# Attention heads on two row halves in turn, a new order of the engines' steps, bf16 one-hots on VectorE and 71 expert tiles

## The edit

- In the first attention the products of the two row halves alternate, and each set of four groups is split into two pairs. The order of the stages changes on TensorE, ScalarE and VectorE.
- The top-2 of the router reads the scores from PSUM, and the copies of its results into per-tile arrays are gone.
- In the route stage the one-hots are made from bf16 operands in a layout with the token index innermost, against two tables that GpSimd fills once in the first stage; GpSimd's product moves to VectorE. The integer steps behind it are regrouped.
- 71 expert tiles instead of 72. The experts' results lie token by token in memory, so that one partition reads one stretch.
- The last combination works on eight tiles at once and adds the two results before the weight.

```diff
-NT = TOPK * B + E
+NT = TOPK * B + E - 1
+M = TOPK * B
...
+                g.wait_ge(s_c, 32)
+                g.tensor_copy(tile_of[:], cf[:, CF_J:CF_J + NT].unsqueeze(2).broadcast_to([P, NT, HB]))
+                g.tensor_copy(row_of[:], cf[:, CF_IOTA:CF_IOTA + P].unsqueeze(2).broadcast_to([P, P, HB]))
...
             v.wait_ge(o["score_mm"], i + 1)
-            v.tensor_copy(o["sc"][:], o["ps"][:, P:P + E]).then_inc(o["score_read"], 1)
+            v.max(topv[:, i, :], o["ps"][:, P:P + E]).then_inc(o["rt_step"], 1)
             yield
-            wait(v, o["score_read"], i + 1)
-            ch = Chain(v, o["rt_step"], i, 4)
-            yield from ch.step(v.max(o["mx8"][:], o["sc"][:]))
-            yield from ch.step(v.max_index(o["ix8"][:], o["mx8"][:], o["sc"][:]))
-            yield from ch.step(v.tensor_copy(topv[:, bass.ds(i, 1), :].rearrange("p a c -> p (a c)"), o["mx8"][:, 0:2]))
-            yield from ch.step(v.tensor_copy(topi[:, bass.ds(i, 1), :].rearrange("p a c -> p (a c)"), o["ix8"][:, 0:2]))
-            ch.end()
+            v.wait_ge(o["rt_step"], i + 1)
+            v.max_index(topi8[:, i, :], topv[:, i, :], o["ps"][:, P:P + E]).then_inc(o["score_read"], 1)
...
-                skewed(B, [[(0, maxima), (2, query), (-6, dve_top(v, o)), (3, norm1), (-3, attended)], (-4, norm2)])
+                skewed(B, [(0, lambda i, k, h: maxima(0, i, k)), [(3, norm1), (-6, dve_top(v, o))],
+                           [(0, max_parts), (2, query), (-3, attended)], (-4, norm2)])
...
-                skewed(B, [(1, lambda i, k, h: operand(0, i, k)), (-1, exps), (1, lambda i, k, h: operand(1, i, k)),
-                                (-5, act_xnT(act, o)), (-2, weighted), (0, max_rows)], slots=4)
+                skewed(B, [(1, lambda i, k, h: operand(0, i, k)), (-1, max_rows), (1, lambda i, k, h: operand(1, i, k)),
+                           (-1, lambda i, k, h: exps(0, i, k)), (-5, act_xnT(act, o)), (-1, lambda i, k, h: exps(1, i, k)),
+                           (-2, weighted)], slots=4)
...
+                upper = [slice(HR * r, HR * r + HR) for r in range(2)]
+                def first(pair, i, k):
+                    if pair == 0:
+                        pe.wait_ge(s["qk_ready"], 2 * i + 2)
+                        pe.wait_ge(s["mask_ready"], i + 1)
+                    for r in range(2):
+                        wait(pe, s["max_done"], 4 * i + 2 * pair + r - 1)
+                        mm(p1[r][:].rearrange("p (t k) -> p t k", t=4), identb,
                            mb[:, bass.ds(i, 1), :].broadcast_to([P, 4, P]), start=True, stop=True)
+                    for t in range(4):
+                        for r in range(2):
+                            last = mm(p1[r][:, t * P:(t + 1) * P], qT[upper[r], k, 4 * pair + t, :],
+                                      kT[upper[r], k, 4 * pair + t, :], start=False, stop=True, skip_group_check=True)
+                            if t == 3:
+                                last.then_inc(s["s1_done"], 1)
...
+                def second(pair, i, k):
+                    if pair == 0:
+                        pe.wait_ge(s["mT_ready"], i + 1)
+                    for r in range(2):
+                        wait(pe, s["exp_done"], 4 * i + 2 * pair + r - 1)
+                        mm(p2[r][:].rearrange("p (t k) -> p t k", t=4), mb[:, bass.ds(i, 1), :].rearrange("p a k -> p (a k)"),
                            identb4, start=True, stop=True)
+                    for t in range(4):
+                        j = 4 * pair + t
+                        for r in range(2):
+                            mm(p2[r][:, t * P:(t + 1) * P], kT[upper[r], k, j, :], qT[upper[r], k, j, :],
+                               start=False, stop=False, skip_group_check=True)
+                        for r in range(2):
+                            last = mm(p2[r][:, t * P:(t + 1) * P], cb[upper[r], CB_SELM + j:CB_SELM + j + 1].broadcast_to([HR, P]),
+                                      mT[upper[r], k % 2, :], start=False, stop=True, skip_group_check=True)
+                            if t == 3:
+                                last.then_inc(s["s2_done"], 1)
...
-                skewed(B, [(-6, pe_score(pe, o, 0)), (-3, turn_out), (1, lambda i, k, h: turn(0, i, k)), (0, first),
-                               (-1, second), (1, lambda i, k, h: turn(1, i, k)), (-5, pe_xnT(pe, o)), (-2, weigh),
-                               (0, turn_m)], slots=4)
+                skewed(B, [(1, lambda i, k, h: turn(0, i, k)), (-6, pe_score(pe, o, 0)), (-3, turn_out),
+                           (0, lambda i, k, h: first(0, i, k)), (-1, turn_m), (1, lambda i, k, h: turn(1, i, k)),
+                           (-1, lambda i, k, h: second(0, i, k)), (0, lambda i, k, h: first(1, i, k)), (-5, pe_xnT(pe, o)),
+                           (-1, lambda i, k, h: second(1, i, k)), (-2, weigh)], slots=4)
...
-                        tt(ohhi, hf[:, ms].unsqueeze(2).broadcast_to([P, H, NT]), jb.unsqueeze(1).broadcast_to([P, H, NT]),
-                           ALU.is_equal).then_inc(s_hi, 1)
-                        tt(ohlo, lf[:, ms].unsqueeze(2).broadcast_to([P, H, P]),
-                           cf[:, CF_IOTA:CF_IOTA + P].unsqueeze(1).broadcast_to([P, H, P]), ALU.is_equal).then_inc(s_lo, 1)
+                        tt(ohhi, hf[:, ms].unsqueeze(1).broadcast_to([P, NT, HB]), tile_of[:], ALU.is_equal).then_inc(s_hi, 1)
+                        tt(ohlo, lf[:, ms].unsqueeze(1).broadcast_to([P, P, HB]), row_of[:], ALU.is_equal).then_inc(s_lo, 1)
+                        v.wait_ge(s_hi, part + 1)
+                        tt(rhs2[:, part % 2, 0], ohhi, cb[:, CB_T + part * HB:CB_T + (part + 1) * HB].unsqueeze(1).broadcast_to([P, NT, HB]),
+                           ALU.mult).then_inc(s_rhs, 1)
...
-                            last = nc.tensor.matmul(pi[:, 0:2 * NT], ohlo2[:, part % 2, m, :], rhs2[:, part % 2, m].rearrange("p a j -> p (a j)"),
+                            last = nc.tensor.matmul(pi[:, 0:2 * NT].rearrange("p (a j) -> p a j", a=2), ohlo2[:, part % 2, :, m], rhs2[:, part % 2, :, :, m],
...
-                        sp.dma_start(yg[:, b:b + per // 2].rearrange("p b n d -> p (b n) d"),
-                                     y_d[1][at:at + per // 2 * TOPK * P, :].rearrange("(m p) d -> p m d", p=P)).then_inc(s_g[c], 16)
+                        sp.dma_start(yg[:, b:b + per // 2].rearrange("p b n d -> p (b n d)"),
+                                     y_d[1][NT * P:, :].rearrange("(p m) d -> p (m d)", m=M)[:, b * TOPK * P:(b + per // 2) * TOPK * P]).then_inc(s_g[c], 16)
...
+                    v.tensor_tensor(yg[:, bs, 0, :], yg[:, bs, 0, :], yg[:, bs, 1, :], ALU.add).then_inc(s_st, 1)
+                    v.wait_ge(s_st, c + 1)
+                    v.scalar_tensor_tensor(xo[:, bs, :], yg[:, bs, 0, :], wt[:, 0, 0:1], xs[:, bs, :], ALU.mult, ALU.add).then_inc(s_x, 1)
```

More of the change, by code:

```diff
@@ L27 @@
 BIG = 1e9
-CF_ID, CF_UPI, CF_IOTA, CF_P, CF_E, CF_THR, CF_J, CF_U, CF_W = 0, 128, 256, 384, 385, 641, 897, 969, 1041
+CF_ID, CF_UPI, CF_IOTA, CF_P, CF_E, CF_THR, CF_J, CF_U, CF_W = 0, 128, 256, 384, 385, 641, 897, 897 + NT, 897 + 2 * NT
 CB_ID, CB_UPS, CB_ONE, CB_TRI, CB_SEL, CB_T, CB_SELM, CB_W = 0, 128, 256, 384, 512, 544, 608, 616
@@ L44, in constants @@
     cf[:, CF_J:CF_J + NT] = np.arange(NT)
-    cf[:, CF_U:CF_U + NT] = (np.arange(NT) - (NT - 1)) * P + p[:, None]
+    cf[:, CF_U:CF_U + NT] = (np.arange(NT) - NT) * P + p[:, None] + 1
     cb = np.zeros((P, CB_W), np.float32)
@@ L51, in constants @@
     cb[:, CB_SEL:CB_SEL + 32] = (p[:, None] % 32 == np.arange(32)) & (p[:, None] < 96)
-    cb[:, CB_T:CB_T + TOPK * B] = np.arange(TOPK * B) + 1
+    cb[:, CB_T:CB_T + M] = np.arange(M) + 1
     cb[:, CB_SELM:CB_SELM + 8] = -((p[:, None] % 8 == np.arange(8)) & (p[:, None] % 64 < 24)).astype(np.float32)
@@ L138, in build @@
     lnsc = sb(keep, "lnsc", [P, P])
-    topv = sb(keep, "topv", [P, B, 2])
+    topv = sb(keep, "topv", [P, B, 8])
+    topi8 = sb(keep, "topi8", [P, B, 8], U32)
     topi = sb(keep, "topi", [P, B, 2])
@@ L144, in build @@
     texp = sb(keep, "texp", [P, NT], I32)
+    HB = M // 4
+    tile_of = sb(keep, "tile_of", [P, NT, HB], BF16)
+    row_of = sb(keep, "row_of", [P, P, HB], BF16)
     ident = cf[:, CF_ID:CF_ID + P]
@@ L210, in router_buffers @@
         o["xnT"] = sb(st, f"xnT{l}", [P, 2, P])
-        o["sc"] = sb(st, f"sc{l}", [P, E])
-        o["mx8"] = sb(st, f"mx8{l}", [P, 8])
-        o["ix8"] = sb(st, f"ix8{l}", [P, 8], U32)
         o["ps"] = ps(st, f"psR{l}")
@@ L408, in query, with maxima @@
                     v.tensor_tensor(qx[:, k, :, 40:48], r, qx[:, k, :, 24:32], ALU.subtract).then_inc(s["qx_ready"], 1)
-                def maxima(i, k, h):
-                    for g in range(4):
+                def maxima(pair, i, k):
+                    for g in (2 * pair, 2 * pair + 1):
                         v.wait_ge(s["s1_done"], 4 * i + g + 1)
@@ L414, in maxima, with max_parts @@
```

(101 more changed lines are left out.)

## The computation

```python
def reference(x, ctx, mask, g_xattn, g_ffn, ...):
    x = x + tanh(g_xattn[0]) * attention(layernorm(x), ctx, ctx, mask)   # 16 heads of 8, softmax over masked scores
    x = x + tanh(g_ffn[0]) * moe0(layernorm(x), ...)                     # top-2 of 8 experts, softmax of the two gates
    x = x + tanh(g_xattn[1]) * mlstm(layernorm(x), ctx, ctx, ...)        # 8 heads of 16, decay matrix instead of softmax
    x = x + tanh(g_ffn[1]) * moe1(layernorm(x), ...)                     # top-2 of 8 experts, weights 1/2, two hidden layers
    return x
```

## Baseline

| what | value |
| --- | --- |
| median of 3 runs | 1385.23 us (1384.15 to 1388.88) |
| profiled execution: its own time, its span | 1380.79 us, 1378.8 us |
| TensorE matmul busy | 1094.0 us (79%) |
| VectorE busy | 887.4 us (64%) |
| ScalarE, GpSimd busy | 571.2 us (41%), 586.4 us (43%) |
| first 345 us to the end of the first attention: TensorE busy in a 35 us stretch | 33.6 us (172 to 207 us) |
| second attention: VectorE busy in a 35 us stretch | 34.76 us (758 to 793 us) |
| last 34 us: DMA share, rate | 0.72, 187 GB/s |

### Its profile

One profiled execution on the slowest core, in us unless ns is written; L12 is line 12 of the kernel. 1 busy time (PEld: TensorE's weight loads), 2 busy tenths in 40 slices (PEclk: granted clock), 3 DMA queues, 4 the chain that ended last, 5 costly groups with the idle time before them and its releaser, 6 DMA issues. The chain is left out here.

```text
span 1378.8 us, 31735 instructions
## 1 busy us (share of the span) xinstructions
PE 1094.0 (79%) x10571; PEld 923.5 (67%) x10571; DVE 887.4 (64%) x3477; ACT 571.2 (41%) x1457; POOL 586.4 (43%) x884
## 2 busy tenths in 40 slices
PE   3999999999237778754957777626999999999990
PEld 1566666666237777753846666416999999999990
DVE  3467777776855555535958999994554555555545
ACT  1355555555113444430127777512444444443430
POOL 3233333431246777742424555342444444444430
PEclk9999999999658999985559999856999999999995
DMA  7101010100043111125200000000000000000107
GB/s 185 46 28 31 27 32 26 33 19 10 9 169 123 49 51 47 51 48 159 70 4 8 14 16 13 19 2 16 25 26 26 25 26 26 24 27 27 24 18 185
DMA packets 77216, 60.73 MB, mean 44 GB/s; under 512 B 16416, under 2 KB 65792, under 8 KB 77056
## 3 DMA queue, kind: packets, MB, share of 16 engines
q1 hardware_dynamic: 60560, 39.79, 9.9%
q0 software_dynamic: 9216, 18.89, 4.9%
q10 hardware_dynamic: 7280, 0.03, 0.3%
HBM read 42.95 MB, written 15.73 MB: 43 GB/s over the span
## 5 line engine op out<-in xcount | busy, mean ns | idle before, releaser
L763 PE MATMUL pm_f<-in_f,w_f 128*128 128x128 f32 x3456 | 421.1, 279 | 9.5 <-ACT in_f L785 7.8
L763 PEld LDWEIGHTS pm_f<-in_f,w_f 128*128 128x128 f32 x3456 | 405.2, 195 | 16.1 <-issue 14.3
L785 ACT ACTIVATE in_f<-pm_f,b_f 128x128 f32<-128x128 f32 x864 | 246.9, 369 | 378.3 <-PE pm_f L763 378.3
L810 DVE COPY w_f<-wts 128x512 f32 x360 | 215.2, 600 | 130.4 <-issue 103.5
L739 POOL DMA_INDIRECT results<-y_f,dst x144 | 145.3, 1009 | 239.9 <-DVE y_f L818 223.2
L735 POOL DMA_INDIRECT xg_f<-normed,src x144 | 173.8, 1207 | 76.1 <-issue 41.1
L773 PE MATMUL pm_f<-w_f,in_f 128*128 128x128 f32 x1152 | 155.0, 278 | 0.9 <-DVE y_f L818 0.9
L415 DVE TENSOR_REDUCE mx<-p 128x4 f32<-128x512 f32 x128 | 86.0, 691 | 95.5 <-PE p L497 95.5
L773 PEld LDWEIGHTS pm_f<-w_f,in_f 128*128 128x128 f32 x1152 | 142.9, 195 | 1.3 <-ACT in_f L785 1.3
L818 DVE TENSOR_TENSOR y_f<-pm_f,b_f 128x128 f32<-128x128 f32 x144 | 41.3, 287 | 133.1 <-PE pm_f L773 132.5
L474 ACT ACTIVATE wts<-p 128x512 f32<-128x512 f32 x128 | 76.5, 597 | 116.2 <-PE p L529 116.2
(11 more groups left out here) (250 smaller groups left out, 2026.9 us busy)
## 6 DMA issues: line engine op xcount, KB each, us to landing
wts<-in_L_ffn_W SPq DMA_DIRECT2D x8, 1024.0 KB, 13.6
wts<-in_L_ffn_W SPq DMA_DIRECT2D x2, 2048.0 KB, 8.8
wts<-in_L_ffn_W SPq DMA_DIRECT2D x16, 256.0 KB, 6.4
normed<-xn SPq DMA_DIRECT2D x64, 64.0 KB, 1.5
yg_b<-results SPq DMA_DIRECT2D x32, 128.0 KB, 2.1
wts<-results SPq DMA_DIRECT2D x8, 512.0 KB, 7.3
xg_f<-normed,src POOLq DMA_INDIRECT x144, 2.9
results<-y_f,dst POOLq DMA_INDIRECT x144, 2.3
```

What stands on the lines that cost most here:

```text
L763: last = mm(to, wb[n][:, k, c * F + f * P:c * F + (f + 1) * P], act_in[n][:, k, c * P:(c + 1) * P], start=c == 0, stop=c == chunks - 1)
L785: last = nc.scalar.activation(act_in[n + 1][:, k, f * P:(f + 1) * P], pmm[n][:, f * P:(f + 1) * P], fn, bias=bb[n][:, k, f:f + 1])
L810: v.tensor_copy(wb[n][:, k, :], frm)
```

## Forecast, written ahead of the run

It took a loop through VectorE's query parts and TensorE to bound the first attention's step near 9.4 us. Gains of 10 + 22 + 8 + 9 + 5 = 54 us from 1380.79 gave 1327 us, between 1285 and 1355.

## On the chip

Change in run time: -4.9%.

The changed kernel takes 1316.85 us (median of 4 runs, 1315.26 to 1317.57) against 1384.69 us before: a ratio of 0.951 with a 95% interval of 0.9485 to 0.9537, 68 us less. The profiled execution took 1316.30 us with a span of 1314.5, against 1380.79 and 1378.8.

The account below looks back on a forecast made before the run.

Parts of the forecast that it names:

- The mechanism that it put first: First attention: TensorE's own work falls to about 7.5 us a step, but a loop through VectorE's query parts sets the step.
- the five terms: Gains summed over the kernel: first attention 10, routes 22, expert tile 8, second attention 9, end 5; together 54 us.
- the expert tile's: Expert stages: one tile less saves at least 5.8 us, with its other products about 8 us.
- the routes: Two route stages: each of four parts falls from 5.38 to about 2.6 us on VectorE in bf16, 22 us together.
- The loop through the query: First attention: two maxima 1.34, weave about 2.5, TensorE about 5.2, and semaphores: near 9.4 us a step.
- the attention term: First attention: the stage gives back only about 10 us, not the 70 of the saved products.
- The strongest counter-case: First attention: halves do not overlap, weave stalls, step 11.1 us, 45 us lost, about 1386 us; slower given 0.03.
- The three copies in the second attention: Second attention, VectorE full: three small copies of about 0.15 us, partly overlapped, save about 9 us.
- The end: End of the kernel: larger reads save 5 us.

## Looking back

### Why the prediction was right, and where its terms were off

The forecast was 1327 us, the 1380.79 us of the profiled execution before less 54 us of gain (from the median of 1385.23 us the same sum gives 1331). 1316.85 us came out, 68 us less than before, and between the two profiled executions 64. The mechanism that it put first was right. Of the five terms only the expert tile's came as said; the largest errors, 22 us too little for the attention and 13 too much for the routes, partly cancelled, and that the forecast came within 10 us is in part luck.

**The main cause.** Of the 64 us between the two profiled executions, 32 come from the first attention, where one tile's step fell from 9.69 to 8.98 us. It takes both parts of the change to this stage, the products on rows 0 to 63 and on rows 64 to 127 running side by side and the new order of the stages. The overlapped products in the old order left the kernel where it was (1381.63 us, ratio 1.000 with 0.9981 to 1.002). The new order, with a product over all 128 rows keeping the halves apart, left the attention step at 9.66 us and its end at 355.2 us against 353.8 before. Together they end it at 321.7.

**The loop through the query, right.** The prediction said that TensorE's own work would fall to about 7.5 us a step (6.9 measured: the step less its waits of 1.59 and 0.46 us), and that the step would not follow, since VectorE makes the query parts behind the second row maxima and those wait for half of TensorE's step. So it is: in a step of 8.98 us TensorE waits 1.59 us for the query parts. With the query parts moved ahead of those maxima, and nothing else, the kernel took 1282.95 us instead of 1316.85, and the step 8.04.

**The size of the attention term, wrong: 10 us forecast, 32 measured.** The loop was put at 9.4 us and is 8.98. VectorE's interleaved operations from the maxima to the last query part (about 2.5) and TensorE's stretch (about 5.2) came as said, 2.49 and 5.23. What was too long is the rest: 1.20 us pass from the start of the two maxima to the next operation where their whole 1.34 us was counted, and semaphores were put at about 0.36 us (9.4 less the other three terms) beside TensorE's stretch, where 0.05 us is left: the other hand-over, 0.09, lies within the 5.23. And the difference was multiplied by the steps alone. The last of the query parts starts 25.1 us earlier (319.6 to 294.5 us), but from there to the last normalised tile the pipeline drains in 27.2 us instead of 34.2, which was not counted.

**The overlap itself, right.** The strongest counter-case was that the two halves would not run side by side. They do: the eight score products of a pair take 0.40 us in the changed kernel, as long as four took before (0.39). The Trainium skill, page "TensorEngine Tiling (Array Packing)", section Key Properties, says that different tiles can load weights and multiply in parallel; for the products the trace agrees, with those 0.40 us.

**The routes, wrong: 22 us forecast, 8.9 measured.** One of the four parts of a route was put at 2.6 us, set by VectorE's one-hots, and takes 4.21, set by TensorE's products. VectorE's operations were sized well (0.75 + 1.22 + 0.74). The step that failed is that TensorE's products were left as they were: the new layout makes TensorE read its moving operand 32 bytes apart, and one product went from 130 to 264 ns at the same granted clock (0.50). With that operand in neighbouring words again the 16 products took 2.09 us, as the 2.08 before, which shows the cause; in that run the strided writes of VectorE and ScalarE took 5.13 and 5.29 us a part instead of 0.74 and 1.24, and the kernel rose to 1334.94 us. The Trainium skill, page "Advanced Engine Details and Errata", section SBUF Cachelines, has a penalty for accesses that each fall into another 16-byte line; the runs agree, with a factor of 2 for TensorE's read, 4 for ScalarE's write and 7 for VectorE's. Whether anything else has a part in these factors was not tried, and the stationary operand, which TensorE read 32 bytes apart in both of these kernels, cost nothing that shows in the 2.09 us.

**The small terms.** One expert tile less was put at 8 us, and the two experts' stages gave 8.5 (1.6 + 6.9). The three copies in the second attention were put at 9 us and the stage gave 4.7: in a stream of independent operations a small one costs its distance to the next one's start, 0.07 us, not its 0.15. The end was put at 5 us for larger reads and gave 10.1: the DMA rate did rise, from 290 to up to 419 GB/s, but the 64 small VectorE operations that took 19.9 us, now 8 in 10.7, were left out of the sum. Before, VectorE waited for the reads only ahead of its first operation, so its operations set that stretch; what fewer of them would bring with the slower reads was not tried.

### What to carry to other kernels

When products get shorter, first write down the loop that goes through more than one engine in one step, with the order of each engine's list; that loop, and not the busiest engine, set this step, and moving one stage in VectorE's list was worth 34 us where the shorter products by themselves were worth nothing. When a layout is turned for the sake of one engine, price the reads and writes of all others in it. And price a small operation in a stream of independent ones by the distance to its successor's start, not by its duration.

### What was not expected of the hardware

TensorE did not hold to the program's order between the two row halves. With four products on rows 0 to 63 written ahead of four on rows 64 to 127, and no product over all rows between them, the eight took 0.41 us, against 0.40 with the halves in turn. With eight ahead of eight, by the order of their starts, four ran alone, then four pairs, then four alone: the second half ran ahead by about four products. With a product over all 128 rows between the halves they ran apart (0.39 to 0.40 us for each four). So the order of the halves inside a pair of groups was worth only 0.10 us a step, although a pair of second groups took 1.32 us in place of 1.08; that the two mask products stand together made most of the overlap.
